# Expert weights brought by DMA from DRAM and multiplied on GpSimd, instead of spread by a matmul and multiplied on VectorE

### Which function is being tuned?

```python
scores = jax.nn.sigmoid(x @ gate_w)
topk_w, topk_i = jax.lax.top_k(scores, TOP_K)                       # TOP_K = 6
topk_w = topk_w / (jnp.sum(topk_w, axis=-1, keepdims=True) + 1e-20)
combine = jnp.sum(jax.nn.one_hot(topk_i, N_EXP, dtype=topk_w.dtype) * topk_w[..., None], axis=1)
g = jnp.einsum('td,edf->tef', x, wg)
u = jnp.einsum('td,edf->tef', x, wu)
act = jax.nn.silu(g) * u
routed = jnp.einsum('tef,efd,te->td', act, wd, combine)
shared = jax.nn.silu(hidden_states @ sg) * (hidden_states @ su) @ sd
return routed + shared
```

### What was edited?

The weights are transposed in float32 (8 transposes into two PSUM banks), copied to SBUF and stored to a DRAM tensor of 32 x 1024. For each chunk two DMAs then read the rows of its experts back, each spread over the partitions of that expert's features, into one of three buffers. GpSimd multiplies the silu by them, and VectorE multiplies u by the product, once. A unit uses two PSUM banks instead of three. GpSimd's other work is dealt out: after the multiplication of a unit it does one piece of it. The loads of the next attention's weights move from the start of the stage to units 6 to 12 of the DMA queue's order.

```diff
-            weighted = weighted_from is not None and n >= weighted_from
-            for kind in ("p", "g", "u", "w")[0 if n == weighted_from else 1:4 if weighted else 3]:
+            for kind in ("p0", "p1", "g", "u")[0 if n == weighted_from else 2:]:
...
     def hidden(self, pe, n):
...
-        if ("w", n) in self.turn:
-            s, rd = self.turn["w", n]
-            if rd:
-                pe.wait_ge(self.read[s], rd)
-            weights(pe, n, self.bank[s], tok).then_inc(self.filled[s], 1)
...
+    def weigh(self, pool, n, weight):
+        pool.wait_ge(self.silu_ready, n + 1)
+        if n >= 2:
+            pool.wait_ge(self.act_ready, n - 1)
+        pool.tensor_tensor(self.silu_w[:, n % 2, :], self.silu[:, n % 2, :], weight, ALU.mult)\
+            .then_inc(self.silu_weighted, 1)
...
     def product(self, dve, n):
         s, rd = self.turn["u", n]
-        dve.wait_ge(self.silu_ready, n + 1)
+        weighted = self.weighted_from is not None and n >= self.weighted_from
+        if weighted:
+            dve.wait_ge(self.silu_weighted, n - self.weighted_from + 1)
+        else:
+            dve.wait_ge(self.silu_ready, n + 1)
         dve.wait_ge(self.filled[s], rd + 1)
         if n >= 3:
             dve.wait_ge(self.act_lo_ready, n - 2)
-        if ("w", n) in self.turn:
-            v = self.own.up(dve.tensor_tensor(self.act_f[:, n % 2, :], self.bank[s][:, :], self.silu[:, n % 2, :],
-                                              ALU.mult))
...
-            dve.tensor_tensor(self.act_c[:, n % 3, :], self.bank[s][:, :], self.act_f[:, n % 2, :], ALU.mult)\
-                .then_inc(self.act_ready, 1)
...
+        dve.tensor_tensor(self.act_c[:, n % 3, :], self.bank[s][:, :], (self.silu_w if weighted else self.silu)[:, n % 2, :],
+                          ALU.mult).then_inc(self.act_ready, 1)
...
+                def spread_weights(c):
+                    if c - NSH >= SPREAD:
+                        sp.wait_ge(un.act_ready, spread_read(c - SPREAD))
+                    e, f = divmod((c - NSH) * P, FE)
+                    n = FE - f
+                    for p0, p1 in ((0, n), (n, P)):
+                        sp.dma_start(spread[p0:p1, (c - NSH) % SPREAD, :], comb_rows[e].partition_broadcast(p1 - p0))\
+                          .then_inc(spread_loaded[(c - NSH) % SPREAD], 16)
+                        e += 1
+
+                for n in range(NU):
+                    for q in range(RAW, NGRP):
+                        if n == max(2 * first_chunk(q - RAW) - 2, 0):
+                            sp.wait_ge(lo_ready, 3 * (q - RAW + 1))
+                            sp.wait_ge(hi_ready, q - RAW + 1)
+                            moe_load(sp, A, q, raw, loaded)
+                    if n in range(6, 14, 2):
+                        kc, half = n // 2 % 2, (n - 6) // 4
+                        sp.dma_start(cm.w1[:, kc, 2560 * half:2560 * (half + 1)],
+                                     A["L1_attn_w_qkv"][kc * P:(kc + 1) * P, 2560 * half:2560 * (half + 1)])\
+                          .then_inc(w1_loaded, 16)
+                    if n == 2 * NSH:
+                        sp.wait_ge(combT_ready, 2)
+                        sp.dma_start(comb_rows, combT[:, :]).then_inc(comb_stored, 16)
+                        sp.wait_ge(comb_stored, 16)
+                        for c in range(NSH, NSH + SPREAD):
+                            spread_weights(c)
+                    for c in range(NSH + SPREAD, NCH + NSH):
+                        if n == spread_read(c - SPREAD):
+                            spread_weights(c)
...
+                            pe.wait_ge(comb_ready, 1)
+                            for ht in range(2):
+                                s, rd = un.turn[f"p{ht}", n]
+                                pe.wait_ge(un.read[s], rd)
+                                for t in range(4):
+                                    m = pe.transpose(bank[s][0:NE, t * P:(t + 1) * P], comb[:, 4 * ht + t, :],
+                                                     ident[:, :])
+                                m.then_inc(un.filled[s], 1)
...
-                    for z in range(3):
-                        dve.wait_ge(vown.sem, v)
-                        v = vown.up(dve.tensor_copy(parts[:, :, z, :], comb[:, :, :]))
...
-                dve.tensor_copy(combT[:, :], bank[s][0:3 * NE, :].bitcast(BF16)).then_inc(combT_ready, 1)
...
+                    for ht in range(2):
+                        s, rd = un.turn[f"p{ht}", 2 * NSH]
+                        dve.wait_ge(un.filled[s], rd + 1)
+                        dve.tensor_copy(combT[:, HT * ht:HT * (ht + 1)], bank[s][0:NE, :]).then_inc(combT_ready, 1)
...
+                def expert_low(q, name):
+                    if name == "g":
+                        pool.wait_ge(hi_ready, q + 1)
+                    pool.tensor_tensor(lo[q % SPLIT][name][:, :, :], raw[q % RAW][name][:, :, :],
+                                       hi[q % SPLIT][name][:, :, :].bitcast(F32), ALU.subtract).then_inc(lo_ready, 1)
...
+                for n in range(NU):
+                    if n >= 2 * NSH:
+                        c, ht = un.unit(n)
+                        pool.wait_ge(spread_loaded[(c - NSH) % SPREAD], 32 * spread_turn(c))
+                        un.weigh(pool, n, spread[:, (c - NSH) % SPREAD, HT * ht:HT * (ht + 1)])
+                    for q in range(1, NGRP):
+                        if 0 <= n - (first_unit(q) - 4) < 3:
+                            expert_low(q, "gud"[n - (first_unit(q) - 4)])
+                    for z in range(len(W1_GROUPS)):
+                        if n == first_unit(z + 3):
+                            center(z)
+                            split_high(z)
+                        if n == first_unit(z + 3) + 1:
+                            split_low(z)
+                    if n == TANH + 2:
+                        scale_graph()
+                    for qk in range(2):
+                        for part in range(2):
+                            if n == NU - 4 + 2 * qk + part:
+                                table(qk, part)
```

More of the change, by code:

```diff
@@ L1003, in __init__ @@
         self.silu = sb("silu", [P, 2, HT])
-        self.act_f = sb("act_f", [P, 2, HT])
+        self.silu_w = sb("silu_w", [P, 2, HT]) if weighted_from is not None else None
         self.act_c = sb("act_c", [P, 3, HT])
@@ L1012, in __init__ @@
         self.act_ready = sem("act_ready")
+        self.silu_weighted = sem("silu_weighted")
+        self.weighted_from = weighted_from
         self.act_hi_ready = sem("act_hi_ready")
@@ L1017, in __init__, with hidden @@
         self.y_turned = sem("y_turned")
-    def hidden(self, pe, n, weights):
+    def hidden(self, pe, n):
         c, ht = self.unit(n)
@@ L1137 @@
 GW = GCH * P
-RAW, SPLIT = 3, 2
+RAW, SPLIT, SPREAD = 3, 2, 3
 def moe_loads(A, q):
@@ L1175, in moe_load, with moe_stage @@
     sp.dma_start(raw[s]["d"][0:FS - P, 1, :], A["L0_ffn_sd"][P:FS, :]).then_inc(loaded[s], 16)
-def moe_stage(nc, cm, A, raw, raw_at, loaded, gate_w, sel, small_loaded, sim, kth, unranked, prefetch, w1_loaded,
+def moe_stage(nc, cm, A, raw, raw_at, loaded, gate_w, comb_rows, small_loaded, sim, kth, unranked, prefetch, w1_loaded,
               early, gam, early_loaded):
@@ L1209, in moe_stage @@
         top = sb("top", [P, NT, 8])
-        rest = sb("rest", [P, NT, NE + 8])
         den = sb("den", [P, NT])
-        comb = sb("comb", [P, NT, NE])
-        parts = sb("parts", [P, NT, 3, NE], BF16)
-        combT = sb("combT", [3 * NE, NT * P], BF16)
+        comb = e_neg
+        spread = sb("spread", [P, SPREAD, NT * P])
         x_turned = sem("x_turned")
@@ L1222, in moe_stage @@
         exp_ready = sem("exp_ready")
-        parts_ready = sem("parts_ready")
+        comb_ready = sem("comb_ready")
         combT_ready = sem("combT_ready")
+        comb_stored = sem("comb_stored")
+        spread_loaded = [sem(f"spread_loaded{s}") for s in range(SPREAD)]
         gate_ready = sem("gate_ready")
@@ L1239, in moe_stage @@
         NU = un.NU
+        spread_read = lambda c: max(n for n in range(NU) if un.unit(n)[0] == c) + 1
+        spread_turn = lambda c: (c - NSH) // SPREAD + 1
         cm.tab = tab = nc.alloc_sbuf_tensor_at("tab", [P, 3, 2, TPB, HD], F32, offset=raw_at)
@@ L1251, in moe_stage @@
         head_columns = lambda z: cm.w1[:, :, W1_COLUMN[W1_GROUPS[z]]:W1_COLUMN[W1_GROUPS[z]] + 512]
-        MEANS, TANH, MASK = 2 * first_chunk(2), 2 * first_chunk(NGRP - 1) - 2, 2 * first_chunk(NGRP - 1)
-        logitsT = un.yT[0:NE, 0, :]
+        first_unit = lambda q: 2 * first_chunk(q)
+        TANH, MASK = first_unit(NGRP - 1) - 3, first_unit(NGRP - 1) + 1
+        rest = un.silu_w[:, 0, 0:NT * (NE + 8)].rearrange("p (t e) -> p t e", t=NT)
+        logitsT, combT = un.yT[0:NE, 0, :], un.yT[0:NE, 1, :]
         NLOAD = [4] + [5] * (NGRP - 1)
@@ L1289, in _ @@
                 m.then_inc(logits_done, 1)
[L1291 to L1296, removed]
                 for n in range(NU + un.DLAG):
```

(106 more changed lines are left out.)

13 lines of the change are left out of this document (removed).

### Where does the old version spend its time?

One profiled execution on the slowest core, in us unless ns is written; L12 is line 12 of the kernel. 1 busy time (PEld: TensorE's weight loads), 2 busy tenths in 40 slices (PEclk: granted clock), 3 DMA queues, 4 the chain that ended last, 5 costly groups with the idle time before them and its releaser, 6 DMA issues. The chain is left out here.

```text
span 1188.0 us, 16759 instructions
## 1 busy us (share of the span) xinstructions
PE 1071.6 (90%) x5388; PEld 831.1 (70%) x5388; DVE 730.3 (61%) x1639; ACT 544.4 (46%) x1396; POOL 451.0 (38%) x534
## 2 busy tenths in 40 slices
PE   8789999999699997899999996859999999978995
PEld 3568888888555553677777774648877877867784
DVE  2685474733388775689999766837257266273534
ACT  3235555456366664322222332555455555454334
POOL 1455343533300100333454332749168187284000
PEclk9999999999799998999999998989999999999898
DMA  7000000000310000711110001000000002000001
GB/s 244 1 1 1 2 1 2 1 1 1 85 37 1 1 1 12 263 41 41 41 41 1 1 1 71 1 1 1 1 1 1 1 1 105 5 2 1 1 1 35
DMA packets 33677, 31.09 MB, mean 26 GB/s; under 512 B 19604, under 2 KB 30805, under 8 KB 32951
## 3 DMA queue, kind: packets, MB, share of 16 engines
q1 hardware_dynamic: 33592, 30.04, 8.2%
HBM read 28.98 MB, written 1.05 MB: 25 GB/s over the span
## 5 line engine op out<-in xcount | busy, mean ns | idle before, releaser
L694 POOL TENSOR_SCALAR L_prob<-L_prob,L_rinv 128x128 f32<-128x128 f32 (+1 forms) x256 | 116.7, 468 | 189.5 <-DVE L_rinv L595 189.3
L590 DVE TENSOR_REDUCE L_nmx<-bank 128x1 f32<-128x128 f32 x128 | 37.0, 289 | 140.0 <-PE bank L327 137.6
L458 ACT ACTIVATE L_prob<-bank,L_nmx 128x128 f32<-128x128 f32 (+1 forms) x256 | 104.7, 419 | 15.8 <-DVE L_nmx L591 15.8
L276 PE MATMUL bank<-w_hi,L_xh 128*128 128x512 f32 x192 | 87.6, 456 | 18.4 <-DVE L_xl L522 12.9
L1065 ACT ACTIVATE M_silu<-bank 128x512 f32<-128x512 f32 x52 | 31.1, 598 | 152.8 <-PE bank L1030 152.8
L497 ACT ACTIVATE L_probT<-bank 128x384 f32<-128x384 f32 x128 | 62.4, 488 | 72.0 <-PE bank L336 69.4
L922 DVE TENSOR_REDUCE X_mx<-bank 128x2 f32<-128x512 f32 x128 | 80.2, 682 | 19.6 <-PE bank L852 19.6
L336 PE MATMUL bank<-ident,L_prob 128*128 128x128 f32 x384 | 65.9, 281 | 24.9 <-POOL L_prob L694 24.9
L689 POOL TENSOR_TENSOR L_q_rot<-L_t_cos,L_t_sin 128x512 f32<-128x512 f32 x40 | 51.2, 1280 | 97.4 <-DVEq L571 97.4
L903 ACT ACTIVATE X_probT<-bank 128x512 f32<-128x512 f32 x128 | 68.0, 607 | 37.1 <-PE bank L861 36.9
L1519 POOL TENSOR_TENSOR M_lo_g<-raw_g,M_hi_g 128x768 fp32r<-128x768 f32 x9 | 16.6, 1845 | 175.6 <-DVE M_hi_d L1359 175.6
(11 more groups left out here) (308 smaller groups left out, 2920.0 us busy)
## 6 DMA issues: line engine op xcount, KB each, us to landing
wA<-in_L_attn_w_qkv SPq DMA_DIRECT2D x4, 1280.0 KB, 12.0
raw_g<-in_L_ffn_wg SPq DMA_DIRECT2D x16, 192.0 KB, 4.2
raw_u<-in_L_ffn_wu SPq DMA_DIRECT2D x16, 192.0 KB, 4.5
raw_d<-in_L_ffn_wd SPq DMA_DIRECT2D x8, 384.0 KB, 5.1
ffn_raw<-in_L_ffn_W SPq DMA_DIRECT2D x3, 1024.0 KB, 7.9
wA<-in_L_attn_Wq SPq DMA_DIRECT2D x4, 512.0 KB, 7.1
wA<-in_L_attn_Wo SPq DMA_DIRECT2D x1, 2048.0 KB, 13.9
P_wo<-in_L_attn_w_o SPq DMA_DIRECT2D x1, 2048.0 KB, 8.0
```

Source lines behind the costliest of these rows:

```text
L276: m = pe.matmul(b_proj[u % 2][:, :], x[:, kc, i * P:(i + 1) * P], ww, start=(kc == 0 and z == 0), stop=(kc == KC - 1 and z == 2))
L458: m = act.activation(prob[:, n % 3, c0:c1], b_score[n % 2][:, c0:c1], ACT.Exp, bias=nmx[:, n % 4, i:i + 1], scale=-1.0, accum_out=rsum[:, ...
L694: m = pool.tensor_scalar(prob[:, n % 3, c0:c1], prob[:, n % 3, c0:c1], rinv[:, n % 4, i:i + 1], 1.0, ALU.mult, ALU.mult)
```

### What were the times without the change?

| what | before |
|---|---|
| median of 3 runs | 1191.11 us |
| the profiled execution, its own time | 1190.18 us |
| its span | 1188.0 us |
| mean granted TensorE clock | 0.97 |
| TensorE matmul busy | 1071.6 us (90%) |
| VectorE busy | 730.3 us (61%) |
| ScalarE busy | 544.4 us (46%) |
| GpSimd busy | 451.0 us (38%) |
| first and last silu of the expert stage start at | 482.5 and 709.1 us |

### Faster or slower?

The kernel needs nearly the same time, 0.35% more.

The changed kernel takes 1196.45 us (median of 20 runs, 1191.03 to 1198.61) against 1192.35 us of the kernel before (20 runs, 1190.19 to 1195.05): a ratio of 1.0035, 95% interval 1.0028 to 1.0043. It is slower by about 4 us. The forecast was 1186 us, in a range from 1181 to 1195.

The account below looks back on a forecast made before the run. The prediction took TensorE as the limit, VectorE close behind: 1191.1 - 11.0 (matmuls) + 4 (DRAM trip) + 3 (waits for GpSimd) - 1 (routing) = 1186.1 us. It predicted 1186 us, 8 times in 10 between 1181 and 1195.

Parts of the forecast that it names:

- TensorE sets the pace, and 48 matmuls fewer save 11.0 us: Weighted units: TensorE never rests, so dropping the weight-spreading matmul from 48 units, 0.229 us each, takes off 11.0 us.
- GpSimd has room: Weighted units: GpSimd's 48 new products, 1.28 us each, with its present 1.7 make about 3 of 4.1 us per unit.
- The trip through DRAM charged with 4 us: Before the first weighted product: weights' round trip takes 9 to 11 us, some 7 hidden by TensorE work; 4 us charged.
- The product's wait for GpSimd and the low part held by a busier GpSimd charged with 3 us together: Weighted units: down projection waits in some units, about half a us per group with a long GpSimd piece; 3 us.
- Shorter routing gives back 1 us: Routing on VectorE: it becomes shorter and gives back about 1 us.
- The rival that was named: 38 ranking units: GpSimd blocks nearly every low part, VectorE limits at 4.5 us, costing 15, near 1198; any slowdown 0.20.

### Why was the prediction wrong?

A unit is one chunk of 128 hidden features for 512 tokens. VectorE multiplies its product and then makes its low part (the activation less its rounded high part, both in SBUF), for which TensorE's down projection waits; the stage is units 4 to 51. The forecast was 1186 us, faster by 5; the kernel became slower by 4 us (1196.45 against 1192.35 us). There are two main causes, and without either the change would have been a gain. The first: GpSimd's 48 multiplications, put into a stage where VectorE was nearly full, push GpSimd's other pieces of work into VectorE's low part, which is held until the piece ends. Without the multiplications the kernel took 1185.61 us; with them made but awaited by nobody, 1192.10. In the traces of these two runs the stage differs by 8.2 us. The second is the weights' first trip through DRAM, 6.5 us: with the first three chunks' weights read from rows that are there from the start, the kernel took 1189.75 us and the stage was 6.4 us shorter. Third, 2.9 us came from loads that bunched in the DMA queue. Against these stands a gain of 10.3 us.

- **TensorE sets the pace, and 48 matmuls fewer save 11.0 us.** Right. A smooth unit went from 4.37 to 4.15 us, 10.3 us from unit 4 to unit 51.
- **GpSimd has room: 1.28 us per multiplication, about 3 us of a unit of 4.1.** Right as a count: the median multiplication took 1298 ns, and GpSimd was busy 41 of 55 us. But room on GpSimd is not room beside VectorE.
- **The trip through DRAM charged with 4 us.** The step was right about the stall and forgot what follows it. TensorE idled 3.88 us; then it ran 12 matmuls at a granted clock of 0.50 in 5.3 us, where they take 2.75 at full clock. Together 6.5 us at unit 6. The trip itself came out near the 9 to 11 us that were forecast: 8.6 us from the first transpose at 498.02 us to GpSimd's start, 9.9 to the first weighted product.
- **The product's wait for GpSimd and the low part held by a busier GpSimd charged with 3 us together, half a us in each group.** The mechanism was the one forecast, the size was not: 8.1 us in units 19 to 44 and 0.85 at unit 14, against 3.45 us in the kernel before, so 5.5 us more. GpSimd starts a piece as soon as its multiplication ends; VectorE starts the product at that same moment and the low part 0.8 us later, in the middle of the piece. But this meeting does not need the wait between them: with the multiplications made and awaited by nobody, 6.93 of the 8.1 us stayed.
- **The loads that moved got no term.** The forecast does not mention the four 1280 KB loads. The queue is in order: an expert group's reload that waited for GpSimd until 527.6 us held three of them and two chunks' spread loads behind it, and VectorE then waited 3.6 us. Unit 16 lost 3.0 us, 0.27 in the kernel before. With the four issued together at unit 6 the kernel took 1193.51 us and that loss fell to 0.2.
- **Shorter routing gives back 1 us.** The routing did become shorter, and a stall of 0.94 us went with it. But from the first silu to that of unit 4 the kernel before needs 17.39 us and the changed one 18.20: after a stall that both have (1.76 and 1.89 us) the granted clock fell in the changed kernel alone, to 0.63 and then 0.55 where the kernel before kept 1.00, and 12 matmuls took 1.5 us longer.

So no single step turned the forecast round: every cost was put too low. Against the forecast's -11.0 + 4 + 3 - 1 = -5 the traces show -10.3 + 6.5 + 5.5 + 2.7 + 0.8 = +5.2 us, where the loads' 2.7 stood at nothing, the trip and the hold were each 2.5 short, and the routing was off by 1.8. The medians moved by 4.1 us. With trip and bunch both removed the kernel took 1187.51 us.

The rival that was named, VectorE held in nearly every unit and a stage of 4.5 us per unit, comes close in time (1198 us) but is wrong in form: between its losses the stage runs at 4.15 us. The low part is held in 32 of the 48 weighted units, but TensorE loses time in 14 of the 26 units from 19 to 44. That a hold need not cost time is seen in the run without multiplications: it had 23 of the 48 low parts held and lost nothing there.

The Trainium skill states the rule: in "SBUF — State Buffer", section "Who interferes with whom", a VectorE instruction with two SBUF inputs contends with a GpSimd instruction that reads SBUF, a cast or tensor_scalar in a two-port mode contends with GpSimd too, and whichever is issued first blocks the other. The traces agree on both sides: the low part grew from 0.69 to 2.04 us and ended 0.54 us after GpSimd's piece, the mean of one cast from 552 to 961 ns between the run without the multiplications and the one with them awaited by nobody, and a GpSimd multiplication from 1.29 to 1.61 us beside VectorE. They agree on what is free of it, too: MAX8 kept 408 ns and the product with one PSUM input 685 ns.

The run without the multiplications takes away both a hold by them and the delay of GpSimd's other pieces into VectorE's low part, and no run parts these two. The trace of the changed kernel does: 33 of its 34 held low parts end right behind one of the other pieces, one behind a multiplication. So the trace puts nearly all of it down to the delay. What stays open: whether another order of GpSimd's pieces would miss the low part was not tried (a wait that keeps the two apart closes a loop around both engines, 1222.27 us), and nothing shows why the granted clock fell after one stall of under 3 us and not after another.

### What carries over to other kernels?

Before work goes to GpSimd, look at what VectorE does on SBUF at the same moment, not at GpSimd's busy share alone, and at where the new work pushes GpSimd's other instructions: here they did the harm, not the multiplications themselves. Taking away VectorE's wait for GpSimd gave back 1.2 of the 8.1 us lost in this way; one more wait made the kernel 26 us slower. A round trip through DRAM in front of a pipeline costs its uncovered wait and can cost the slow clock after it (here 3.9 and 2.5 us), so start it early enough or give the first chunks another source. When loads are moved along an in-order queue, look at the waits of what stands in front of them.

### What was not expected of the hardware?

- After 3.88 us without a matmul TensorE's granted clock was 0.50 for 5.3 us of full work, and then rose again: 2.5 us, two thirds of the stall once more. At unit 16 it idled 2.78 us and the granted clock stayed at 1.00. But in the run without multiplications the clock fell to 0.50 after 2.79 us at unit 6, and before unit 4 it fell after 1.89 us: the length of the stall alone doesn't tell.
- The hold reaches small instructions: VectorE's tensor_scalar on the means, 128x8, has a mean of 221 ns in the kernel before and 802 ns in the changed one.
- Removing the trip, the bunch of loads or both didn't move the losses of units 19 to 44: 8.10, 8.15, 8.13 and 8.13 us in four kernels, in the same units each time.
